# Key and value weights cast from float32 by every load, instead of being kept as bfloat16 in DRAM

**Profile.** How to read it: one execution, slowest core, us unless ns; L and a number is a source line. 1 busy time by engine, 2 the same in 40 slices (tenths; PEclk the granted TensorE clock), 3 DMA queues, 4 the chain that set the end, 5 groups by cost and what they waited for, 6 DMA issues and landing times.

```text
span 2883.2 us, 45989 instructions; the slowest of 8 cores (2848.6 to 2883.2 us)
## 1 busy us (share of the span) xinstructions
PE 2784.0 (97%) x15072; PEld 1444.6 (50%) x15072; DVE 1681.0 (58%) x2449; ACT 1097.6 (38%) x1654; POOL 69.7 (2%) x132
## 2 busy tenths in 40 slices
PE   6999999999999999999999999999999999999997
PEld 5556766666844444444344344444444444444443
DVE  6556455554366666666666656665675767433444
ACT  3323222232288888888922322333333321000003
POOL 0000000000000000000100000000000000000000
PEclk9999999999999999999988899999999999999998
DMA  8977697765445455322553656686665674745458
GB/s 206 232 154 173 159 214 202 194 178 172 118 107 110 96 118 106 96 67 70 158 125 118 130 88 96 107 160 103 117 121 88 130 141 146 162 94 114 75 131 264
DMA packets 75523, 392.14 MB, mean 136 GB/s; under 512 B 9376, under 2 KB 9376, under 8 KB 50080
## 3 DMA queue, kind: packets, MB, share of 16 engines
q0 software_dynamic: 19200, 178.79, 36.9%
q1 hardware_dynamic: 56096, 210.41, 23.3%
HBM read 462.51 MB, written 96.53 MB: 194 GB/s over the span
## 4 chain that ended last, share of the span: by engine, by line
PE 86%; DVE 5%; DMA 4%; issue 3%; ACT 2%; DVEq 0%; SPq 0%; ACTq 0%; POOLq 0%
PE ps L874 27%; PE ps L677 22%; PE ps L949 13%; PE ps L742 6%; PE ps L812 6%; PE ps L781 5%; PE ps L836 4%; ACT P L1076 2%; PE ps L621 1%; DVE R L1397 1%; DMA xe<-x_all 1%; PE ps L884 1%; PE ps L641 1%; DMA raw<-wvb 1%; DMA raw<-wkb 1%
## 5 line engine op out<-in xcount | busy, mean ns | idle before, releaser
L1076 ACT ACTIVATE P<-ps 128x1024 bf16<-128x1024 f32 x512 | 520.0, 1026 | 106.0 <-PE ps L742 63.9
L874 PE MATMUL ps<-YB,uraw 128*128 128x512 bf16 x1488 | 331.9, 380 | 0.0
L812 PE MATMUL ps<-P,VB 128*128 128x512 bf16 x1024 | 304.4, 379 | 14.4 <-DVE Oun L1371 13.0
L1137 ACT COPY us<-ps 128x512 f32<-128x512 f32 x192 | 112.6, 587 | 449.4 <-PE ps L874 449.4
L1032 ACT COPY sc<-ps 128x256 f32<-128x256 f32 (+1 forms) x258 | 112.8, 437 | 435.0 <-PE ps L677 401.8
L1397 DVE TENSOR_TENSOR R<-P,P 128x1024 bf16<-128x1024 bf16 x256 | 176.7, 691 | 172.4 <-ACT P L1076 165.3
L1535 DVE TENSOR_TENSOR us<-ps,us 128x512 f32<-128x512 f32 x192 | 131.1, 690 | 213.6 <-ACT us L1137 114.9
L874 PE MATMUL ps<-YT,uS 128*128 128x512 bf16 x1024 | 234.8, 383 | 3.0 <-DVE YT L1455 3.0
L874 PEld LDWEIGHTS ps<-YB,uraw 128*128 128x128 bf16 x1488 | 145.8, 98 | 176.1 <-issue 2.5
L742 PE MATMUL ps<-QT,km 128*128 128x512 bf16 x768 | 228.1, 379 | 4.3 <-ACT P L1076 2.7
L949 PE MATMUL ps<-comb,hs 128*128 128x512 bf16 x896 | 223.1, 379 | 1.3 <-ACT hs L1127 1.3
(11 more groups left out here) (167 smaller groups left out, 3903.5 us busy)
## 6 DMA issues: line engine op xcount, KB each, us to landing
uraw<-w POOLq DMA_DIRECT2D x31, 2048.0 KB, 16.8
xf<-x_all SPq DMA_DIRECT2D x28, 1024.0 KB, 10.4
draw<-w2b POOLq DMA_DIRECT2D x13, 2048.0 KB, 15.9
raw<-wvb POOLq DMA_DIRECT2D x11, 2048.0 KB, 16.6
vd<-stg SPq DMA_DIRECT2D x16, 1024.0 KB, 16.0
VB<-vd SPq DMA_DIRECT2D x16, 1024.0 KB, 10.5
raw<-wkb POOLq DMA_DIRECT2D x6, 2048.0 KB, 19.3
kd<-stg SPq DMA_DIRECT2D x12, 1024.0 KB, 10.6
```

Of the source, the lines that this page charges most:

```text
L812: last = e.matmul(bank(4 + hh), VB[h % 2][:, t * 128:(t + 1) * 128], P[m % 4][:, hh * 512:(hh + 1) * 512], start=(t == 0), stop=(t == TAU ...
L874: last = e.matmul(bank(b), left, token_part(p, YB, YT, kj, 0, 512), start=(p in ("P1", "P2", "P7") and kj == 0), stop=(kj == 7), skip_grou ...
L1076: e.activation(P[m % 4][:, :], ps[m % 2][:, :], AF.Exp, bias=EXP_SHIFT, scale=EXP_SCALE).then_inc(s_exp, 1)
```

**Timings so far.**

| what | value |
|---|---|
| measured time, median of 3 | 2860.68 us |
| profiled execution, its own time | 2884.7 us |
| its span on the slowest core (core 3) | 2883.2 us |
| spans of the eight cores | 2848.6 to 2883.2 us |
| TensorE busy | 2784.0 us, 97% |
| VectorE busy | 1681.0 us, 58% |
| queue of casting transfers (q0) | 178.79 MB, 36.9% of the 16 engines' span |
| queue of plain transfers (q1) | 210.41 MB, 23.3% |
| TensorE in 70 to 290 us | 210.93 of 220.00 us busy, DMA share 0.83 |
| TensorE in 290 to 520 us | 227.79 of 230.00 us busy, DMA share 0.75 |
| TensorE in 520 to 740 us | 217.71 of 220.00 us busy, DMA share 0.68 |

**Task.**

```python
x = x + layernorm(attn(layernorm(x)))
x = x + layernorm(ffn(layernorm(x)))
# attn: q, k, v = h @ wq.T + bq, h @ wk.T + bk, h @ wv.T + bv   (2048 x 2048 each)
#       softmax(q k^T / sqrt(128)) v per head, then @ wo.T + bo
# ffn:  hidden = silu(h @ W1.T) * (h @ W3.T)      (8192 wide)
#       fwht(hidden) (Walsh-Hadamard over 8192) @ W2.T
```

**Patch.** The tensors wk_bf and wv_bf go, with their stores (four of each) and the semaphores of stores and plain loads. Every chunk of keys and values in all groups is loaded from float32 by GpSimd's queue with the cast on the way. The key half of the qk chunk and the seven woven key blocks are loaded in the same way; load_k moves from SyncE's program into GpSimd's, between the loads of query blocks and the copies of the output weights. raw_free waits for the matmuls of chunk c-2 alone.

```diff
--- before.py
+++ after.py
@@ -83,8 +83,6 @@
     consts = nc.dram_tensor("consts", [128, 256], BF16, kind="ExternalInput").ap()
     out = nc.dram_tensor("out", [SP, D], F32, kind="ExternalOutput").ap()
 
-    wk_bf = nc.dram_tensor("wk_bf", [8, 128, 4096], BF16).ap()
-    wv_bf = nc.dram_tensor("wv_bf", [4, 128, 8192], BF16).ap()
     wo_bf = nc.dram_tensor("wo_bf", [4, 128, 8192], BF16).ap()
     kd = nc.dram_tensor("kd", [NH, 128, 3072], BF16).ap()
     vd = nc.dram_tensor("vd", [NH, 128, SB], BF16).ap()
@@ -249,8 +247,6 @@
         s_memset = sem("s_memset")
         s_x = [sem(f"s_x{i}") for i in range(6)]
         s_raw = [sem(f"s_raw{i}") for i in range(2)]
-        s_rawp = [sem(f"s_rawp{i}") for i in range(2)]
-        s_ws = [sem(f"s_ws{i}") for i in range(2)]
         s_var = sem("s_var")
         s_std = sem("s_std")
         s_dve = sem("s_dve")
@@ -339,38 +335,13 @@
         def chunk_done(e, c):
             e.wait_ge(s_mm, PM * (LAST[c] + 1))
 
-
-        def cast_load(c):
-            n, kind, i = CHUNKS[c]
-            return n == 0 or (n < 3 and kind == "v") or (n == 1 and kind == "k" and i >= 2)
-
-
-        cast_total = [16 * sum(1 for z in range(c + 1) if z % 2 == c % 2 and (cast_load(z) or CHUNKS[z][1] == "qk")) for c in range(NC)]
-        plain_total = [16 * sum(1 for z in range(c + 1) if z % 2 == c % 2 and not cast_load(z)) for c in range(NC)]
-
         def raw_ready(e, c):
-            if cast_total[c]:
-                e.wait_ge(s_raw[c % 2], cast_total[c])
-            if plain_total[c]:
-                e.wait_ge(s_rawp[c % 2], plain_total[c])
-
-
-        def keeps(c):
-            n, kind, i = CHUNKS[c]
-            return n == (2 if kind == "v" else i // 2) and kind != "qk"
-
-        ws_total = [16 * sum(1 for z in range(c + 1) if z % 2 == c % 2 and keeps(z)) for c in range(NC)]
-
-        def left(e, kind, i):
-
-            c = CHUNKS.index((2 if kind == "v" else i // 2, kind, i))
-            e.wait_ge(s_ws[c % 2], ws_total[c])
+
+            e.wait_ge(s_raw[c % 2], 16 * sum(2 if CHUNKS[z][1] == "qk" else 1 for z in range(c % 2, c + 1, 2)))
 
         def raw_free(e, c):
             if c >= 2:
                 chunk_done(e, c - 2)
-                if ws_total[c - 2]:
-                    e.wait_ge(s_ws[c % 2], ws_total[c - 2])
 
         def store_done(e, c):
 
@@ -403,7 +374,8 @@
                     if kind == "qk":
                         raw_free(e, c)
                         e.dma_start(out=raw[c % 2][:, 0:4096], in_=wqb[0]).then_inc(s_raw[c % 2], 16)
-                    elif cast_load(c):
+                        e.dma_start(out=raw[c % 2][:, 4096:8192], in_=wkb[0]).then_inc(s_raw[c % 2], 16)
+                    else:
                         raw_free(e, c)
                         if kind == "k":
                             e.dma_start(out=raw[c % 2].ap().rearrange("p (b n) -> p b n", b=2),
@@ -413,6 +385,15 @@
                     if c == POS[3]:
                         chunk_done(e, POS[3] - 1)
                         e.dma_start(out=qraw[0][:, :], in_=wqb[1]).then_inc(s_rq[0], 16)
+
+                def load_k(b):
+                    if b == 1:
+                        chunk_done(e, NC - 1)
+                    else:
+                        e.wait_ge(s_pj, 7 * (b - 1))
+                    e.dma_start(out=kraw[:, :], in_=wkb[b // 2 + 1]).then_inc(s_rk, 16)
+
+                load_k(1)
                 for b in range(2, NB, 2):
                     if b == 2:
                         chunk_done(e, NC - 1)
@@ -422,9 +403,13 @@
                     if b < 10:
 
                         for z in range(4):
+                            if z == 2:
+                                load_k(b + 1)
                             e.wait_ge(s_sc, TAU * (b - 1) + 16 * z)
                             e.dma_start(out=wo_bf[b // 2 - 1, :, z * 2048:(z + 1) * 2048],
                                         in_=wob[b // 2 - 1, :, z * 2048:(z + 1) * 2048]).then_inc(s_wc, 16)
+                    else:
+                        load_k(b + 1)
                 e.wait_ge(s_wc, 16 * 16)
                 e.wait_ge(s_pj, 7 * NB)
                 e.dma_start(out=bo[:, :], in_=brow[0:1, :].partition_broadcast(128)).then_inc(s_bo, 16)
@@ -483,13 +468,6 @@
                 e.dma_start(out=vd[0:4, :, 0:SP].rearrange("h p k -> p h k"),
                             in_=stg[1].ap().rearrange("p (h k) -> p h k", h=4)).then_inc(s_stv, 16)
                 for c, (n, kind, i) in enumerate(CHUNKS):
-                    if keeps(c):
-                        raw_ready(e, c)
-                        if kind == "k":
-                            e.dma_start(out=wk_bf[2 * i:2 * i + 2].rearrange("b p n -> p b n"),
-                                        in_=raw[c % 2].ap().rearrange("p (b n) -> p b n", b=2)).then_inc(s_ws[c % 2], 16)
-                        else:
-                            e.dma_start(out=wv_bf[i], in_=raw[c % 2][:, :]).then_inc(s_ws[c % 2], 16)
                     if n < 3 and kind == "k":
                         for m in (8 * (n + 1) + 2 * i + 2, 8 * (n + 1) + 2 * i + 3):
                             if m < 32:
@@ -503,18 +481,6 @@
                         else:
                             e.dma_start(out=vd[4 * i:4 * i + 4, :, n * SP:(n + 1) * SP].rearrange("h p k -> p h k"),
                                         in_=stg[c % 2].ap().rearrange("p (h k) -> p h k", h=4)).then_inc(s_st[c % 2], 16)
-                    z = c + 2
-                    if z < NC and not cast_load(z):
-                        raw_free(e, z)
-                        zn, zkind, zi = CHUNKS[z]
-                        left(e, "v" if zkind == "v" else "k", zi)
-                        if zkind == "k":
-                            e.dma_start(out=raw[z % 2].ap().rearrange("p (b n) -> p b n", b=2),
-                                        in_=wk_bf[2 * zi:2 * zi + 2].rearrange("b p n -> p b n")).then_inc(s_rawp[z % 2], 16)
-                        elif zkind == "v":
-                            e.dma_start(out=raw[z % 2][:, :], in_=wv_bf[zi]).then_inc(s_rawp[z % 2], 16)
-                        else:
-                            e.dma_start(out=raw[z % 2][:, 4096:8192], in_=wk_bf[0]).then_inc(s_rawp[z % 2], 16)
                     if c == POS[3]:
                         store_done(e, POS[3] - 1)
                         store_done(e, POS[3] - 2)
@@ -529,13 +495,6 @@
                 store_done(e, NC - 1)
                 e.dma_start(out=VB[1][:, :], in_=vd[1]).then_inc(s_vb[1], 16)
 
-                def load_k(b):
-                    if b == 1:
-                        chunk_done(e, NC - 1)
-                    else:
-                        e.wait_ge(s_pj, 7 * (b - 1))
-                    e.dma_start(out=kraw[:, :], in_=wk_bf[b // 2 + 1]).then_inc(s_rk, 16)
-
                 def inverse(h):
 
                     e.wait_ge(s_rc, h + 1)
@@ -545,15 +504,12 @@
                         e.wait_ge(s_nrm, h)
                     e.dma_start(out=rinvb[:, :], in_=rsd[h:h + 1, :].partition_broadcast(128)).then_inc(s_rb, 16)
 
-                load_k(1)
                 for h in range(1, NH):
                     if h + 1 < NH:
                         e.wait_ge(s_sc, TAU * (h - 1) + 24)
                         e.dma_start(out=km[(h + 1) % 2][:, :], in_=kd[h + 1]).then_inc(s_km[(h + 1) % 2], 16)
                         e.wait_ge(s_pv, TAU * h)
                         e.dma_start(out=VB[(h + 1) % 2][:, :], in_=vd[h + 1]).then_inc(s_vb[(h + 1) % 2], 16)
-                    if h % 2 == 0 and h + 1 < NB:
-                        load_k(h + 1)
                     inverse(h - 1)
                 inverse(NH - 1)
```

**Outcome.** The kernel needs nearly the same time, 0.3% less.

The kernel after takes 2853.23 us (median of 8 runs), the kernel before in the same rounds 2863.26 us. The ratio is 0.997, with an interval of 0.9958 to 0.9982, so the change makes the kernel 0.2 to 0.4% faster. Ratios here compare only executions in which the clock of no die was held down; without the two others of the kernel before and the one of the kernel after, the medians are 2861.68 and 2853.02 us, 8.7 us apart.

A forecast was written before the change was run, and what follows sets the result against it. TensorE was taken to bound the projection stage. With 3 to 7 us back in group 0 and 0 to 3 us lost entering group 3, net about 4 us gained, it predicted 2857 us, range 2848 to 2868.

The forecast's parts named there:

- What bounds the stage: Projection stage: TensorE bounds it, busy nearly without a gap from 152.99 us on, with weight loads two chunks ahead.
- casting loads stay hidden: Groups 1 to 3 and the attention's seven blocks: a 16.6 us casting chunk load hides behind about 25 us of TensorE.
- The loss at the entry to group 3: Value chunk cast behind the query block from 667.62 us: lands 17 to 28 us after issue, 0 to 3 us lost.
- The gain in group 0: Chunk 3's load waits for a store holding its buffer; TensorE's wait and slower matmuls cost 7 us, 3 to 7 back.
- The way to the other side: Eight cores' float32 reads crowd, eleven chunk loads each some 1 us late, clock dips: about 2872 us; slower over 0.2%: 0.18.

**Why the prediction was right, and where it was not.**

**What bounds the stage, and that casting loads stay hidden.** The forecast was that TensorE bounds the projections and that casting loads of 16 to 20 us fit behind chunks of 25 us. That held. With every load cast, a value chunk took 16.4 us at the median, TensorE waited for no load between 70 and 800 us on core 3 (on core 4 once, 0.2 us), and a kernel with all loads cast and the stores put back gained nothing over the kernel before (ratio 1.0032, 0.9994 to 1.007; two of its three executions took 2862.13 and 2860.21 us against 2861.1, and in the third two cores had a clock of 0.81 for over 100 us). So together the casts neither cost nor gave time that the runs can see. The forecast counted eleven and a half chunk loads newly cast; the bytes say ten and a half, which changes no term of its sum.

**The loss at the entry to group 3.** There the first value chunk is loaded behind a query block in the same queue, and it is now a casting load. The forecast was a landing 17 to 28 us after issue and 0 to 3 us lost. On core 3 the landing was at 24.6 us, inside, and VectorE waited 2.81 us; but TensorE's idle time there stayed at 4.7 us. On two of the eight cores it grew, by 1.5 and 0.7 us. So the loss was 0 on most cores and inside the range on all: VectorE's wait reached TensorE only in part.

**The gain in group 0**, the first 1024 tokens, in which the kernel before stored two cast chunks of key weights (2 MB each). This is the step that failed. The forecast took the wait of core 3 for chunk 3, whose buffer the second store held, and the slow matmuls behind it, 7 us, and counted 3 to 7 us, with the hold of the buffer as the mechanism and net 4 us. The group was 7.7 us shorter on the median core and the latest core 10.7 us earlier at the end of the chunk of first query and key blocks (qk). The whole change was worth 8.7 us (ratio 0.997, 0.9958 to 0.9982), twice the forecast, inside the range given; a gain of over 0.2% had been given a chance of 0.38, less than no change. The mechanism was only in part the right one: the hold costs time, but the forecast left out what the bytes of the stores do to other transfers. With the load of chunk 3 issued as late as before but no store, TensorE waited 0 to 2.4 us for it, where four cores of the kernel before waited 3.4 to 5.5 us, and the kernel took 2856.7 us against 2859.7 us for the kernel before in the same rounds (medians of the executions under 2870 us): about a third of the gain was left. With the bytes of two stores in group 0 and no buffer held, TensorE waited 9.2 to 10.4 us and the kernel took 1.0016 times the time before (1.0002 to 1.003). So each of the two costs time without the other, and how they share the 8.7 us isn't separated.

**The main cause** is that the eight stores are gone. Without them the kernel stands at 0.997 of the time before; with the eight stores put back, and every load still cast, at 1.0032 (0.9994 to 1.007). In group 0 they cost in two ways. A store of 2 MB took some 30 us (27.9 to 34.1 us for the second one), and on core 3 the load of chunk 3 into its buffer went out 8 us later than without stores (132.44 against 124.34 us). And the stores crowd the transfers beside and behind them: on core 3 the two row blocks of x issued at 112 us were in flight 23.7 us at the median against 9.7 us, and chunk 3 20.31 us against 15.50 us when it was issued as late without stores. The store was over when chunk 3 was issued; the DMA engines were still working off what it had pushed back, with a share of 1.02 from 130 to 150 us against 0.70 and 0.78. Which of the two was late last differed by core: in the profile before, four cores waited 3.4 to 5.5 us for chunk 3 and three waited 2.8 to 4.7 us for x, one of them for both. The Trainium skill says in DMA: Bandwidth & Descriptors, under Queues, rings and completion order, that each DMA engine takes turns between its queues packet by packet, and that SyncE has one ring on each of the same engines. The trace agrees as far as it goes: with the bytes of two stores in group 0, a row block of x queued by SyncE behind a store landed 31.5 us after its issue on core 4 (87 to 119 us), while without stores the slowest row block of that stretch took 11.5 us on that core.

**The later stores.** The forecast gave them no cost, without a reason. Taken alone they had one: with only the six later stores left, the stretch from the end of group 0 to the end of the qk chunk took 440.1 and 440.2 us in two different kernels (median over cores), against 436.7 us with none. The ratios of these two kernels, 0.9982 (0.9956 to 1.0007) and 0.9989 (0.9975 to 1.0003), say the same less sharply. With all eight stores the stretch took 438.5 us in the kernel before, and 434.5 to 437.8 us on the six cores of full clock in the kernel with every load cast and the stores put back, much as with none (434.9 to 438.0). So the costs don't add. In the kernel before the cores leave group 0 spread over 7.4 us (251.4 to 258.8), with the six later stores alone they leave it within 1.6 us (247.7 to 249.3). It may be that stores of cores in step crowd each other more; no run separates that, and it stays open. Nor do the casts leave the stores alone: the four value stores took 16.7 to 19.1 us (medians of the eight cores) in the kernel before and 22.1 to 25.2 us where every load was cast, so what a store costs depends on the loads beside it.

**The way to the other side.** Float32 reads of eight cores were to crowd each other, by some 1 us for each chunk load, and the clock was to dip, for 2872 us. The time shows nothing of that: in 340 to 480 us TensorE waited for no load on any core, with a casting key chunk in flight for 17.5 to 19.5 us on the three cores read. The plain load of a key chunk took 13.8 to 15.3 us there in the kernel before, so the loads did get longer, and the 25 us of a chunk hid it.

**What to carry to other kernels.**

A copy kept in DRAM to save later read bytes costs a store, and the store is paid where loads with little slack run beside it, behind it in the queue, or into the buffer that it reads; weigh it in that stretch, not by the total of bytes. A transfer that nobody waits for can be the one that makes another late: look at the time in flight of its neighbours with and without it. Read a wait on several cores before naming its mechanism, because the slowest core's wait may be only one of the forms that the same cause takes; and judge an experiment by the slowest core too, because a cost of 1 us on the median core can be one of 4 us there.

**What the runs showed of the hardware.**

A plain store of 2 MB from SBUF was no faster than a casting load that lands as many bytes, though the load reads 4 MB: on core 3 of the kernel before, the four key stores took 27.4 us and the four value stores 17.1 us at the median, the casting loads of chunks 16.6 and 19.3 us. Key stores (two blocks of 1 MB) and value stores (one of 2 MB) differ in layout and in the stage that they run in; which of the two makes the difference is not separated.

TensorE's granted clock can stay down for 100 us while the engine is busy. In the profiled execution of the kernel before, cores 2 to 5 came out about 30 us longer than the best cores. The stretches of core 3, with the columns time, busy time of TensorE, its weight loads, VectorE, ScalarE and GpSimd, then granted clock, DMA share and GB/s:

```profile
1460.00:1470.00 10.00, 5.68 (x24) 2.17 (x23) 2.98 (x4) 0.00 (x0) 0.53 (x1) 0.91 0.60 158
1470.00:1480.00 10.00, 10.00 (x41) 4.23 (x40) 7.98 (x14) 1.49 (x2) 0.00 (x0) 0.86 0.96 157
1480.00:1550.00 70.00, 70.00 (x316) 31.50 (x315) 46.42 (x83) 18.80 (x30) 0.00 (x0) 0.81 0.45 130
1550.00:1570.00 20.00, 20.00 (x90) 8.88 (x88) 12.44 (x22) 6.26 (x8) 0.00 (x0) 0.81 0.46 127
```

In 1460 to 1470 TensorE was idle for 4.32 us. From 1480 to 1570 us its mean granted clock is 0.81, between the levels of 1.2 and 2.4 GHz, with TensorE busy throughout. In the 70 us from 1480 the kernel after has 386 matmuls, not 316, and a clock of 1.00:

```profile
1480.00:1550.00 70.00, 70.00 (x386) 34.12 (x385) 53.30 (x92) 22.82 (x35) 0.00 (x0) 1.00 0.50 158
```

With the stores put back, cores 6 and 7 of one execution had the same 0.81 from about 160 to 300 us, behind waits of 5.5 and 5.2 us for chunk 3, and ended 22 to 37 us later than the other cores. Other cores of that execution waited 5.9 to 6.1 us and kept their clock, and what starts such a stretch is not shown. None of it bears on the ratio of 0.997, which is made by executions without it; it does widen the intervals of three experiments.
